# Buffer rings for x, FFN inputs, outputs and v, weight preparation spread over the first turns, and a new instruction order, in a fused two-attention, two-FFN kernel

## The diff under test

x_ln becomes a ring of 5 buffers that also serves as residual, y_in and the new y_mid rings of 3, y_out and v_win rings of 2. The second load of x and the DMA copies go. The preparation of masks and weights becomes steps that run once, inside the turns of sequence 0, with its own order of loads; a turn -1 is added. Two tasks change hands: the weight scaling goes from VectorE to GpSimd, the evacuation of the weights from VectorE to ScalarE. The order of the steps on all four compute engines is new. The diff is cut; the new orders stand behind it as lists, (T1,0) for a step of FFN c = 0 and so on.

```diff
+X_RING, Y_RING, OUT_RING, V_RING = 5, 3, 2, 2
...
-        x_ln = sb("x_ln", [P, TILES, D])
+        x_ln = sb("x_ln", [P, X_RING, TILES, D])
+        v_win = sb("v_win", [P, V_RING, NW, HP, 2, VW])
-        x_res = sb("x_res", [P, TILES, D])
+        y_in = sb("y_in", [P, 2, Y_RING, TILES, D])
+        y_mid = sb("y_mid", [P, Y_RING, TILES, D])
+        y_out = sb("y_out", [P, OUT_RING, TILES, D])
-        f_res = sb("f_res", [P, 2, TILES, D])
-        b_res = sb("b_res", [P, TILES, D])
...
         def all_turns(eng, turn):
-            for t in range(TURNS):
+            for t in range(-1, TURNS):
...
+            sp.dma_start(x_ln[:, 0], x_v[0]).then_inc(done["x_loaded_0"], 16)
...
             def load_x(T):
-                T.wait(done["a_xn"], LAG_A1 + 1)
-                sp.dma_start(x_ln[:], x_v[T.seq(LAG_A1)]).then_inc(done["x_ln_loaded"], 16)
-            def load_residual(T):
-                T.wait(done["y1"], LAG_A2 + 1)
-                sp.dma_start(x_res[:], x_v[T.seq(LAG_A2)]).then_inc(done["x_res_loaded"], 16)
+                if T.seq(LAG_A1) == 0:
+                    return
+                T.wait(done["y1"], LAG_A1 + X_RING)
+                q = T.seq(LAG_A1)
+                sp.dma_start(x_ln[:, q % X_RING], x_v[q]).then_inc(done[f"x_loaded_{q % X_RING}"], 16)
             def store(T):
                 T.wait(done["y_out_1"], LAG_F[1], TILES)
-                sp.dma_start(out_v[T.seq(LAG_F[1])], y_out[:, 1]).then_inc(done["out_stored"], 16)
-            def f_keep(T, c):
-                T.wait(done[f"f_xn_{c}"], LAG_F[c])
-                T.wait(done[f"y_out_{c}"], LAG_F[c] + 1, TILES)
-                sp.dma_start(f_res[:, c], y_in[:, c]).then_inc(done[f"f_kept_{c}"], 16)
-            def b_keep(T):
-                T.wait(done["b_xn"], LAG_B)
-                T.wait(done["y3"], LAG_B + 1, TILES)
-                sp.dma_start(b_res[:], y_out[:, 0]).then_inc(done["b_kept"], 16)
+                q = T.seq(LAG_F[1])
+                sp.dma_start(out_v[q], y_out[:, q % OUT_RING]).then_inc(done[f"out_stored_{q % OUT_RING}"], 16)
             def turn(T):
-                T1, T2 = T.later(1), T.later(2)
+                TE, T1, T2 = T.later(-1), T.later(1), T.later(2)
                 if T.on(LAG_A1): load_x(T)
-                if T.on(LAG_F[0]): f_keep(T, 0)
                 if T1.on(LAG_F[1]): store(T1)
-                if T.on(LAG_F[1]): f_keep(T, 1)
-                if T.on(LAG_A2): load_residual(T)
-                if T.on(LAG_B): b_keep(T)
             all_turns(sp, turn)
-            sp.wait_ge(done["out_stored"], 16 * SEQS)
+            for r in range(OUT_RING):
...
+            def weights_scaled(T):
+                if T.seq(LAG_A1):
+                    return
+                pool.wait_ge(ffn_scale, 3)
+                pool.tensor_tensor(ffn_q[:].rearrange("p (b k) -> p b k", k=FP4_BLOCK),
+                                   ffn_raw[:].rearrange("p (b k) -> p b k", k=FP4_BLOCK),
+                                   w_amax[:].unsqueeze(2).to_broadcast([P, WCOLS // FP4_BLOCK, FP4_BLOCK]), ALU.mult
+                                   ).then_inc(ffn_step, 1)
...
+            for i, w in enumerate((wq, wk, wv, wo)):
+                act.dma_start(w_raw[:, i, :], w).then_inc(w_loads, 16)
...
             def v_evac(T):
                 T.wait(done["v_ps"], LAG_A1)
-                T.wait(done["pv"], LAG_A1 + 1, 2 * TILES)
...
             def a_stats(T):
-                stats(T, "a_{}", LAG_A1, x_ln, a_bn, a_mv, "a1_vec", A1_STEPS, "x_ln_loaded", 16)
+                q = T.seq(LAG_A1)
+                dve.wait_ge(done[f"x_loaded_{q % X_RING}"], 16 * (q // X_RING + 1))
+                stats(T, "a_{}", LAG_A1, x_ln[:, q % X_RING], a_bn, a_mv, "a1_vec", A1_STEPS, None)
+            def bias_split(T):
+                if T.seq(LAG_A1):
+                    return
+                dve.wait_ge(x0_rows, N_ROWS)
+                dve.wait_ge(ident_made, 4)
+                flat_bias = bias[:].rearrange("p a d -> p (a d)")
+                dve.tensor_copy(bias_parts[:, 0], flat_bias).then_inc(bias_made, 1)
...
+            def weight_scales(T):
+                if T.seq(LAG_A1):
+                    return
+                dve.wait_ge(ffn_loads, N_FFN)
+                dve.tensor_reduce(w_amax[:], ffn_raw[:].rearrange("p (b k) -> p b k", k=FP4_BLOCK), AX, ALU.max,
+                                  apply_absolute_value=True).then_inc(ffn_scale, 1)
+                dve.wait_ge(ffn_scale, 1)
...
             def f_residual(T, c, i):
                 T.wait(done[f"f_down_{c}"], LAG_F[c], TILES, i + 1)
-                T.wait(done[f"f_kept_{c}"], LAG_F[c], 16)
+                q = T.seq(LAG_F[c])
                 if c == 0:
-                    T.wait(done["b_kept"], LAG_F[0] + 1, 16)
+                    out = y_mid[:, q % Y_RING, i]
                 else:
-                    T.wait(done["out_stored"], LAG_F[1] + 1, 16)
-                dve.tensor_tensor(y_out[:, c, i], ps_x[:, FC * P:FC * P + D], f_res[:, c, i], ALU.add
+                    if q >= OUT_RING:
+                        dve.wait_ge(done[f"out_stored_{q % OUT_RING}"], 16 * (q // OUT_RING))
+                    out = y_out[:, q % OUT_RING, i]
+                dve.tensor_tensor(out, ps_x[:, FC * P:FC * P + D], y_in[:, c, q % Y_RING, i], ALU.add
                                   ).then_inc(done[f"y_out_{c}"], 1)
...
             def b_residual(T):
                 T.wait(done["b_out"], LAG_B)
                 T.wait(done["b_vec"], LAG_B, len(B_STEPS))
-                T.wait(done["b_kept"], LAG_B, 16)
-                T.wait(done["f_kept_1"], LAG_B + 1, 16)
+                q = T.seq(LAG_B) % Y_RING
                 for i in range(TILES):
-                    dve.scalar_tensor_tensor(y_in[:, 1, i], ps_m[:, i * P:i * P + P], b_rs[:, i:i + 1],
-                                             b_res[:, i], ALU.mult, ALU.add).then_inc(done["y3"], 1)
+                    dve.scalar_tensor_tensor(y_in[:, 1, q, i], ps_m[:, i * P:i * P + P], b_rs[:, i:i + 1],
+                                             y_mid[:, q, i], ALU.mult, ALU.add).then_inc(done["y3"], 1)
...
             def a_residual(T):
                 T.wait(done["a_out"], LAG_A2)
-                T.wait(done["x_res_loaded"], LAG_A2, 16)
-                T.wait(done["f_kept_0"], LAG_A2 + 1, 16)
-                dve.tensor_tensor(y_in[:, 0], ps_a[:, 0:L].rearrange("p (i d) -> p i d", d=D), x_res[:], ALU.add
-                                  ).then_inc(done["y1"], 1)
+                q = T.seq(LAG_A2)
+                dve.tensor_tensor(y_in[:, 0, q % Y_RING], ps_a[:, 0:L].rearrange("p (i d) -> p i d", d=D),
+                                  x_ln[:, q % X_RING], ALU.add).then_inc(done["y1"], 1)
...
             def qk(T):
                 T.wait(done["a_xt"], LAG_A1)
+                if T.seq(LAG_A1) == 0:
+                    pe.wait_ge(zeroed, 1)
+                    pe.wait_ge(w_evac, 2)
+                    pe.wait_ge(bias_made, 8)
                 mm(ps_m[:], ones[:], bias_rows[:, 0:2 * D].unsqueeze(1).to_broadcast([P, TILES, 2 * D]), True, False)
                 for i in range(TILES):
                     z = mm(ps_m[:, i * L:i * L + L], a_xt[:, QD + i * P:QD + i * P + P], wqk_t[:], False, True)
```

More of the change, by code:

```diff
@@ L300, in load_residual @@
-            def load_residual(T):
-                T.wait(done["y1"], LAG_A2 + 1)
-                sp.dma_start(x_res[:], x_v[T.seq(LAG_A2)]).then_inc(done["x_res_loaded"], 16)
+                sp.dma_start(dst, bass.AP(w.tensor, w.offset, [[0, P], [1, w.shape[0]]])).then_inc(x0_rows, 16)
+            for w, wd in enumerate((w_gate, w_up)):
+                for c in range(FC):
+                    n = P if c < FC - 1 else FT
+                    sp.dma_start(ffn_raw[0:n, (w * FC + c) * P:(w * FC + c) * P + D],
+                                 wd[c * P:c * P + n, :]).then_inc(ffn_loads, 16)
@@ L328, in _ @@
             all_turns(sp, turn)
-            sp.wait_ge(done["out_stored"], 16 * SEQS)
+            for r in range(OUT_RING):
+                sp.wait_ge(done[f"out_stored_{r}"], 16 * len(range(r, SEQS, OUT_RING)))
         @block.gpsimd
         def _(pool):
[L334 to L337, removed]
@@ L353, in _ @@
[L353 to L361, removed]
@@ L363, in _ @@
[L363 to L378, removed]
+                                   pattern=[[-1, P]], channel_multiplier=1).then_inc(ident_made, 1)
+            pool.wait_ge(ident_made, 4)
+            def window_masks(T):
+                if T.seq(LAG_A1):
+                    return
+                pool.memset(win_mask[:], 0.0).then_inc(win_made, 1)
+                for base, step, slope in ((-1, 1, -1), (QD, -1, 1)):
+                    pool.wait_ge(win_made, 1 if base < 0 else 1 + H4)
+                    for h in range(H4):
+                        m = win_mask[QD * h:QD * h + QD]
+                        pool.affine_select(out=m, in_=m, compare_op=ALU.is_ge, fill=NEG, base=base,
```

(181 more changed lines are left out.)

409 lines of the change are left out of this document (193 added, 216 removed).

## The computation

```python
x = x + window_attn(layernorm(x))   # 16 heads of 8, causal window 32, RMS-normed q and k, biases
x = x + ffn(layernorm(x))           # silu(fp4(x) @ fp4(w_gate).T) * (fp4(x) @ fp4(w_up).T), FF 352
x = x + causal_attn(layernorm(x))   # one head, softmax(x Wq (x Wk).T / sqrt(128)) @ (x Wv)
x = x + ffn(layernorm(x))           # the same FFN weights
```

## Where the time went without the edit

| what | value |
|---|---|
| time, median of 3 runs (lowest to highest) | 1001.42 us (999.26 to 1003.28) |
| profiled execution: its time, its span | 1007.46 us, 1005.7 us |
| busy over the span: PE, DVE, ACT, POOL | 852.9, 816.6, 650.5, 500.6 us |
| busy in 400 to 600 us: PE, DVE, ACT, POOL | 184.03, 178.25, 147.41, 111.98 us |
| granted PE clock: 400 to 600, 920 to 960, 960 to 1006 us | 1.00, 0.77, 0.65 |
| first layernorm statistics (a_bn) of sequences 0, 1 and 31 start at | 28.7, 40.35 and 868.2 us |
| a_bn's waits for the DMA of x_ln over the span | 30.2 us, 24 times |

### Its profile

The page is one execution under the profiler, slowest core; times in us unless marked ns, Lnnn a source line. Parts: engine busy times, 40 slices in busy tenths (PEclk is TensorE's granted clock), DMA queues, the critical chain, the costliest instruction groups (busy, mean ns, idle before and its releaser), DMA issues. The chain is left out here.

```text
span 1005.7 us, 33492 instructions
## 1 busy us (share of the span) xinstructions
PE 852.9 (85%) x12145; PEld 608.1 (60%) x12145; DVE 816.6 (81%) x2886; ACT 650.5 (65%) x1506; POOL 500.6 (50%) x902
## 2 busy tenths in 40 slices
PE   0577899999989899999999999999999898887755
PEld 0344566667666666666666666666666666665543
DVE  7356798988888789899988888988888888887542
ACT  0255677767777677777777777777677777775331
POOL 5113355545565455555555555555455555554431
PEclk9997999999999799999999999999999999999766
DMA  2000001110011011110011110111100111100000
GB/s 56 17 17 2 22 29 34 34 34 17 24 34 33 29 34 34 33 34 28 16 31 34 34 34 29 33 34 35 34 24 17 33 35 33 34 23 28 22 16 17
DMA packets 42916, 28.60 MB, mean 28 GB/s; under 512 B 3648, under 2 KB 42752, under 8 KB 42752
## 3 DMA queue, kind: packets, MB, share of 16 engines
q1 hardware_dynamic: 41808, 25.91, 8.4%
q10 hardware_dynamic: 944, 0.54, 0.2%
HBM read 9.66 MB, written 4.19 MB: 14 GB/s over the span
## 5 line engine op out<-in xcount | busy, mean ns | idle before, releaser
L421 POOL TENSOR_TENSOR f_hs<-f_h,h_inv 128x704 f32<-128x704 f32 x64 | 88.7, 1386 | 148.7 <-DVE h_inv L851 148.7
L429 POOL TENSOR_TENSOR f_hq<-f_hr,h_short 128x352 f32<-128x352 f32 x128 | 99.0, 785 | 100.2 <-DVE f_hr L674 100.2
L1029 PEld LDWEIGHTS ps_x<-wd_t,f_ht 128*128 128x128 f32 x768 | 105.5, 200 | 43.3 <-ACT f_ht L471 17.5
L1029 PE MATMUL ps_x<-wd_t,f_ht 128*128 128x128 f32 x768 | 117.0, 291 | 7.5 <-ACT f_ht L471 7.5
L1029 PE MATMUL ps_g<-wgu_t,f_xt 128*128 128x352 f32 x256 | 106.0, 496 | 0.7 <-ACT f_xt L471 0.7
L768 DVE TENSOR_REDUCE mx<-ps_s 128x8 f32<-128x512 f32 x128 | 81.4, 657 | 27.9 <-PE ps_s L1029 27.9
L1029 PE MATMUL ps_u<-wgu_t,f_xt 128*128 128x352 f32 x256 | 99.6, 471 | 0.0
L471 ACT ACTIVATE probs_t<-ps_pt 128x512 f32<-128x512 f32 x128 | 77.5, 606 | 33.5 <-PE ps_pt L1107 33.5
L1161 PE MATMUL ps_x<-ident,f_hq 128*128 128x128 f32 x384 | 69.6, 292 | 29.0 <-POOL f_hq L429 16.5
L491 ACT ACTIVATE f_tanh<-ps_g 128x352 f32<-128x352 f32 x128 | 60.5, 473 | 47.4 <-PE ps_g L1029 44.5
L471 ACT ACTIVATE f_ht<-ps_x 128x384 f32<-128x384 f32 x128 | 62.8, 491 | 40.7 <-PE ps_x L1161 40.6
(11 more groups left out here) (184 smaller groups left out, 2235.5 us busy)
## 6 DMA issues: line engine op xcount, KB each, us to landing
f_res<-y_in SPq DMA_DIRECT2D x64, 128.0 KB, 2.0
x_ln<-in_L_attn_a_x_dram SPq DMA_DIRECT2D x32, 128.0 KB, 3.5
x_res<-in_L_attn_a_x_dram SPq DMA_DIRECT2D x32, 128.0 KB, 2.4
b_res<-y_out SPq DMA_DIRECT2D x32, 128.0 KB, 3.6
out_dram<-y_out SPq DMA_DIRECT2D x32, 128.0 KB, 1.8
ffn_raw<-in_L_ffn_w_down_dram ACTq DMA_DIRECT2D x1, 176.0 KB, 6.1
ffn_raw<-in_L_ffn_w_gate_dram ACTq DMA_DIRECT2D x2, 64.0 KB, 4.7
ffn_raw<-in_L_ffn_w_up_dram ACTq DMA_DIRECT2D x2, 64.0 KB, 5.3
```

Of the source, the lines that this page charges most:

```text
L421: pool.tensor_tensor(f_hs[:, c].rearrange("p (b k) -> p b k", k=FP4_BLOCK), f_h[:, c].rearrange("p i (b k) -> p (i b) k", k=FP4_BLOCK), h_ ...
L429: pool.tensor_tensor(f_hq[:, c, i, 0:FF].rearrange("p (b k) -> p b k", k=FP4_BLOCK), f_hr[:, c, i * FF:i * FF + FF].rearrange("p (b k) -> ...
L1029: return pe.matmul(out, lhsT, rhs, start=start, stop=stop, skip_group_check=True)
```

## A guess before measuring

The prediction took VectorE and TensorE together to bind the steady turns. From 1001 us it subtracted 36 for the wait for x and 15 for the first turns, giving 950 us, range 925 to 978.

## Timing with the edit

Run time went down by 2.5%.

The changed kernel takes 976.61 us (973.49 to 979.85, 4 runs) against 1001.36 us; the ratio is 0.9754, 95% interval [0.9716, 0.9791]. That is 24.8 us less where 51 were forecast. The profiled execution took 976.28 us with a span of 974.5 us, that of before 1007.46 us, 6 us above its own median; spans therefore differ by 31 us where the medians differ by 25.

A forecast was written before the change was run, and what follows sets the result against it.

The forecast's parts named there:

- The wait for x: VectorE's statistics idle for the DMA of x, delaying TensorE's residual; the ring removes it, 1.2 us for each of 30 turns, 36 us.
- The first turns: Start of the kernel: with weights prepared later the first product can start near 15 us instead of 33.21; 15 us net.
- The new order: Steady turns: the new order wins a little of the shorter waits, such as 3.1 us for o_n; no separate size.
- the 5% for slower: Rival, chance 0.05: new order makes VectorE and TensorE wait once more per turn, 30 turns with 2 us more, near 1010 us.
- bind the steady turns together: Steady turns of 27.6 us: VectorE busy about 24.6, TensorE 25.4, each sometimes waiting; at most about 2 to 3 us to regain.

## Looking back

### Why the prediction had the direction and half the size

The main cause of the measured 24.8 us: rings that load x early and weight preparation inside the first turns bring about 39 us, and the new order of the steps takes about 14 us of it back. The changed kernel with the old order of the steps takes 962.75 us, ratio 0.9611 [0.9561, 0.9661], which is 39 us of 1001; with the new order 976.61 us, ratio 0.9754 [0.9716, 0.9791]. So of the 26 us that the result lacks of the forecast 51 about 14 are the price of the order, which the prediction had put at a small gain, and about 12 are missing from the gain that it expected of the wait for x. A turn below is one round of the pipeline, in which one sequence leaves it.

**The wait for x: right in kind, too large in size.** The prediction said that VectorE's idle time for the DMA of x, 1.07 us a turn, delays the residual that TensorE waits for, and took 1.2 us a turn for 30 turns, 36 us, with a little of other waits. With the rings, the old order and the preparation ahead of the first turn, TensorE's wait for that residual fell from 1.16 to 0.27 us a turn, the median turn fell from 27.6 to 26.4 us, and the kernel took 974.45 instead of 1003.26 us. But only the 26 turns between the first and the 27th store of an output are steady, and in the profiled executions they became 26.5 us shorter, 1.0 us each; 5.6 us more came ahead of the first store, where the first statistics start 6 us sooner. What the prediction did not see is why x came late. It was not the one buffer but the place of the load in SyncE's order, behind the output store: with that load moved and still one buffer, VectorE's wait went from 9.6 us in nine turns to none and the kernel from 1000.09 to 985.23 us. The Trainium skill, "Perfetto Trace Analysis", Optimization Strategy, says that the same gap coming back on an engine that should be saturated can mean too few buffers; here the gap closed with the buffer count unchanged.

**The first turns: right.** It took 15 us net for weights prepared later. In the changed kernel with the old order the first output store came at 149.2 us, where the kernel before had it at 164.8, 15.6 us sooner. Preparation put back ahead of the first turn, the changed kernel took 993.23 us, ratio 0.9898 against 0.9754, 14 to 17 us more.

**The new order: the step that failed.** The prediction counted the order as neutral to slightly useful ("a little of the shorter waits ... won by the new order", with the wait for o_n as its example) and left waits that it makes to the 5% for slower. With rings and preparation kept the same, new order against old cost 18.8 us with the preparation first (993.23 against 974.45 us) and about 14 us with it spread. Two parts show in the traces:

- *Steady turns.* With rings and preparation the same, the new order cleared three short waits of TensorE that the old one had left, each below 0.3 us a turn (the residuals y_in and y_mid and the probabilities of the causal attention). It made two longer ones. The wait for o_n, the normalised output of the window attention, grew from 0.21 to 0.94 us (0.34 in the kernel before), because VectorE runs a 0.89 us rounding between the test of o_n and its guard, the step that sets bad values to zero. A wait for v_win came with 0.61 us, because TensorE comes back to the bank of the v products after 0.9 us of other work, where ScalarE's two copies take 1.27 us (both in the turn from 309 us). The turn is 26.9 us, not 26.4, which is 13 us in 26 turns, where 10 to 11 were measured. Kernels of either order also have some turns of 28 to 30 us, so these do not explain the difference. The Trainium skill, "TensorE: Matmul & The Clock Gate", Architectural detail, calls VectorE's and ScalarE's queues strictly first in, first out; the trace agrees, with the guard at 315.66 us behind a rounding that it does not need.
- *The end.* The prediction left the last turns out of its sum. From the 27th store to the last the changed kernel takes 120.8 us instead of 114.0, and with the old order 111.5. The new list puts steps of the last sequence behind steps of the one before: from its residual y_in to its last output it takes 33.5 instead of 30.2 us. Where the rest of the 9 us lies stays open.

Taking one made wait away did not give its size back. With the guard of o_n run early its wait fell from 0.94 to 0.26 us, but 0.43 us returned as a wait for k_st, the keys that ScalarE copies, and the kernel took 973.07 us, not clearly less than the changed one. With the guard early and one of the two copies of v left out, the wait for v_win went too, and the turn was 26.4 us, that of the old order, at 959.40 us; ScalarE then also has 0.6 us less work a turn, so this shows the size of the two waits and not that of v_win alone.

The prediction also held VectorE and TensorE to bind the steady turns together. No run here separates the two: a turn is 25.1 to 25.4 us plus TensorE's waits in all eight kernels, and 25.1 to 25.7 us plus VectorE's.

### What to carry to other kernels

In a pipeline of engines with fixed programs a turn is each engine's work plus its waits, so the sum comes out for every engine and names no bottleneck. It does price a change: count the waits that it clears on the busiest engines and those that it makes, and take a wait away in a run of its own before its size is counted as gain. A new order of steps is a change with its own price and is to be timed apart from the buffers it comes with; it also sets the last turns, where a step that stands behind another sequence's steps delays the end. A wait for a load may come from its place in the issuing engine's order, and moving one line tells that before buffers are added.

### What the runs showed of the hardware

In one steady turn of the changed kernel TensorE's granted clock fell to half, 1.2 of 2.4 GHz. In the 9 us before it was busy but for one wait of 0.94 us for o_n, which ended at 343.07 us. Windows (us of the stretch; busy us of PE, PEld, DVE, ACT, POOL; granted clock, DMA share, GB/s):

```profile
344.00:345.00 1.00, 1.00 (x35) 0.56 (x27) 0.96 (x4) 1.00 (x3) 0.39 (x1) 1.00 0.00 0
346.00:347.00 1.00, 1.00 (x6) 0.94 (x6) 0.25 (x2) 0.47 (x1) 0.50 (x1) 0.50 0.03 8
```

The four steady turns from 200 to 600 us with such a stretch last 28.5 instead of 26.9 us. The same wait stands in all steady turns, so it does not tell by itself when the clock falls; the cause stays open.

The weight scaling (128 x 1120 float32, two inputs) took 2.14 us on GpSimd after the change and 1.33 us on VectorE before, each measured once. The Trainium skill, "GPSIMD Engine Reference", Engine selection, puts GpSimd at about twice the time of VectorE for two inputs; this trace shows 1.6 times, and the trace decides.
